# Low halves of the second-layer weights on VectorE, expert mixing on GpSimd, and 104 warm-up products

### Which function is being tuned?

```python
x = x + ffn(conv(x, cond, w9, cw, bias))         # grouped 9-tap convolution, then the FFN
x = x + router(mixed_conv(x, cond, ...))

def ffn(x):                                      # h = 2752; each weight is tiled 4 times, plus a rank-2 term
    gate = silu(lin(x, w1q, a1, b1)); up = lin(x, w3q, a3, b3)
    return lin(gate * up, w2q, a2, b2)

def mixed_conv(x, emb, ...):                     # 8 experts, 64x64 weights each
    att = softmax(mlp(emb) @ W2 + b2)            # 32 x 8
    agg_w = einsum("bk,koi->boi", att, weight[..., 0])
    agg_b = att @ bias_k
    return einsum("boi,bih->boh", agg_w, x) + agg_b[:, :, None]
# router: softmax over 64 experts, top 8, out = flat * w_sum + w_dense @ expert_bias
```

### What does the change do?

The number of warm-up products at the start goes from 27 to 80, and 12 more stand before the transposes of x's last quarter and 12 before the first convolution. GpSimd no longer makes low halves of `w2`; VectorE makes all six, slots 0 and 1 inside the last steps of the layer stage and the rest ahead of their use. `spread_attention` (which gives `attB`) moves on TensorE from behind slot 3 of the second layer to behind slot 1. The mixing goes to GpSimd, with a tree of additions in place of the reduction, and starts once `attB` is there.

```diff
-WARM = 27
+WARM = 80
+WARM_TURN = 12
-W2POOL = 3
...
@@ gpsimd
-            def split_w2(s):
-                pool.wait_ge(w2H_ok, s + 1)
-                pool.tensor_tensor(w2L[:, s], w2raw[:, s], w2H[:, s].bitcast(F32), ALU.subtract).then_inc(w2L_pool, 1)
-
-            for s in range(W2POOL):
-                split_w2(s)
+            def mixing(p):
+
+                by = attB[:, p, :].rearrange("p (k o) -> p k o", o=1).to_broadcast([P, KEXP, CH + 1])
+                if p:
+                    pool.wait_ge(agg_ok, 3 * p)
+                pool.tensor_tensor(mixed[:], mix_w, by, ALU.mult).then_inc(mixed_ok, 1)
+                pool.wait_ge(mixed_ok, 3 * p + 1)
+                pool.tensor_tensor(mixed[:, 0:4], mixed[:, 0:4], mixed[:, 4:8], ALU.add).then_inc(mixed_ok, 1)
+                pool.wait_ge(mixed_ok, 3 * p + 2)
+                pool.tensor_tensor(mixed[:, 0:2], mixed[:, 0:2], mixed[:, 2:4], ALU.add).then_inc(mixed_ok, 1)
+                pool.wait_ge(mixed_ok, 3 * p + 3)
+                for s in halves:
+                    pool.tensor_tensor(agg[s, p, s], mixed[s, 0, 0:CH], mixed[s, 1, 0:CH], ALU.add).then_inc(agg_ok, 1)
+                pool.wait_ge(agg_ok, 3 * p + 2)
+                pool.tensor_tensor(agb[:, p:p + 1], mixed[:, 0, CH:], mixed[:, 1, CH:], ALU.add).then_inc(agg_ok, 1)
+
+            pool.wait_ge(in_c, 16)
+            pool.wait_ge(attB_ok, 1)
+            pool.wait_ge(zero_agg, 1)
+            for p in range(PAIRS):
+                mixing(p)
...
@@ vector
-            def mixing(p):
-
-                w = attB[:, p, :].rearrange("p (k o) -> p k o", o=1).to_broadcast([P, KEXP, CH + 1])
-                dve.tensor_tensor(mixed[:], mix_w, w, ALU.mult).then_inc(mixed_ok, 1)
-                dve.wait_ge(mixed_ok, p + 1)
-                dve.tensor_reduce(mixsum[:], mixed[:].rearrange("p k o -> p o k"), AX.X, ALU.add).then_inc(mixsum_ok, 1)
-                dve.wait_ge(mixsum_ok, p + 1)
-                for a in range(2):
-                    s = halves[a]
-                    dve.tensor_copy(agg[s, p, s], mixsum[s, 0:CH]).then_inc(agg_ok, 1)
-                dve.tensor_copy(agb[:, p:p + 1], mixsum[:, CH:]).then_inc(agg_ok, 1)
-
...
@@ vector, end of the layer loop over i and what follows
-            split_w2(W2POOL)
-            split_h(FULL - 1)
+                if i == UP - 2:
+                    split_w2(0)
+                    split_w2(1)
+            split_w2(2)
             dve.wait_ge(att_exp, 1)
             dve.reciprocal(atts[:, 2:3], atts[:, 1:2]).then_inc(att_rs, 1)
             dve.wait_ge(att_rs, 1)
             dve.tensor_scalar(att[:], att[:], atts[:, 2:3], None, ALU.mult).then_inc(att_ok, 1)
-            for s in range(W2POOL + 1, FULL + 1):
-                split_w2(s)
+            split_h(FULL - 1)
+            split_w2(3)
+            dve.wait_ge(attB_ps, 1)
+            dve.tensor_copy(attB[:].rearrange("p n k -> p (n k)"), ps[:, 2, 0:PAIRS * KEXP]).then_inc(attB_ok, 1)
+            split_w2(4)
+            split_w2(FULL)
             dve.wait_ge(z2_ps, 1)
             dve.tensor_scalar(z2s[:], ps[:, 6, 0:TOK], SCALING, None, ALU.mult).then_inc(z2s_ok, 1)
-            dve.wait_ge(attB_ps, 1)
-            dve.tensor_copy(attB[:].rearrange("p n k -> p (n k)"), ps[:, 2, 0:PAIRS * KEXP]).then_inc(attB_ok, 1)
...
-            dve.wait_ge(attB_ok, 1)
-            dve.wait_ge(zero_agg, 1)
-            for p in range(PAIRS):
-                mixing(p)
             dve.wait_ge(ebH_ok, 1)
...
@@ tensor
             def conv(p, steps):
+                if p == 0:
+                    keep_warm(WARM_TURN, 0)
...
                 for t in range(LT):
+                    if (p, t) == (0, 6):
+                        keep_warm(WARM_TURN, 0)
...
                 for d in range(ND):
                     second(0, d, range(s, s + 1))
+                if s == 1:
+                    spread_attention()
             z2_units(range(UNITS - 2, UNITS)).then_inc(z2_ps, 1)
             router_sums()
-            spread_attention()
```

More of the change, by code:

```diff
@@ L122, in build @@
         mixed = sb("mixed", [P, KEXP, CH + 1])
-        mixsum = sb("mixsum", [P, CH + 1])
         attl = sb("attl", [NS, KEXP])
@@ L181, in build @@
             sem(n) for n in ("warm_ok", "ones_ok", "pad_ok", "zero_agg", "zero_rem", "zero_lora"))
-        mlp_ps, mlp_ok, att_ps, attl_ok, att_max, att_exp, att_rs, att_ok, attB_ps, attB_ok, mixed_ok, mixsum_ok, agg_ok = (
+        mlp_ps, mlp_ok, att_ps, attl_ok, att_max, att_exp, att_rs, att_ok, attB_ps, attB_ok, mixed_ok, agg_ok = (
             sem(n) for n in ("mlp_ps", "mlp_ok", "att_ps", "attl_ok", "att_max", "att_exp", "att_rs", "att_ok", "attB_ps", "attB_ok",
-                             "mixed_ok", "mixsum_ok", "agg_ok"))
+                             "mixed_ok", "agg_ok"))
         turned_x, xT_ok, bH_ok, BT_ok = (sem(n) for n in ("turned_x", "xT_ok", "bH_ok", "BT_ok"))
@@ L200, in build @@
             sem(n) for n in ("rem_sum", "rem_swap", "rem_all", "rem_hi", "rem_ok"))
-        w2H_ok, w2L_dve, w2L_pool, ebH_ok, eb_ok = (sem(n) for n in ("w2H_ok", "w2L_dve", "w2L_pool", "ebH_ok", "eb_ok"))
+        w2H_ok, w2L_ok, ebH_ok, eb_ok = (sem(n) for n in ("w2H_ok", "w2L_ok", "ebH_ok", "eb_ok"))
         a2_ok, hsH_ok, hsL_ok, z2_ps, z2s_ok, z2sum_ps, z2hi_ok, z2_ok, ffn_ps, x1_ok = (
@@ L252, in wait_w2 @@
         def wait_w2(eng, s):
[L254 to L257, removed]
+            eng.wait_ge(w2L_ok, s + 1)
         def x_tile(p, t):
@@ L607, in split_w2 @@
                 if s < FULL:
-                    dve.tensor_tensor(w2L[:, s], w2raw[:, s], w2H[:, s].bitcast(F32), ALU.subtract).then_inc(w2L_dve, 1)
+                    dve.tensor_tensor(w2L[:, s], w2raw[:, s], w2H[:, s].bitcast(F32), ALU.subtract).then_inc(w2L_ok, 1)
                 else:
                     dve.scalar_tensor_tensor(w2L[:, FULL + 1], w2t[:].bitcast(F32), A("wtail"), w2raw[:, FULL + 1],
-                                             ALU.mult, ALU.add).then_inc(w2L_dve, 1)
+                                             ALU.mult, ALU.add).then_inc(w2L_ok, 1)
             dve.memset(ones[:], 1.0).then_inc(ones_ok, 1)
```

### What did one profiled run look like?

One profiled execution on the slowest core, in us unless ns is written; L12 is line 12 of the kernel. 1 busy time (PEld: TensorE's weight loads), 2 busy tenths in 40 slices (PEclk: granted clock), 3 DMA queues, 4 the chain that ended last, 5 costly groups with the idle time before them and its releaser, 6 DMA issues.

```text
span 104.8 us, 1750 instructions; the slowest of 8 cores (100.4 to 104.8 us)
## 1 busy us (share of the span) xinstructions
PE 89.1 (85%) x675; PEld 73.6 (70%) x675; DVE 66.2 (63%) x137; ACT 47.5 (45%) x92; POOL 12.6 (12%) x14
## 2 busy tenths in 40 slices
PE   6533999998799999999988999999991599999740
PEld 6422676587699888998877886868670597889630
DVE  0035612539998977999999639902599900377590
ACT  5004226687597876689565669100000033712610
POOL 7000000110000000979900000000000000000000
PEclk9995579999999999999999999999999859999997
DMA  1979999999999999700000000000000000001305
GB/s 19 247 191 270 321 231 314 351 323 319 328 308 349 316 330 344 267 16 6 0 0 0 0 6 0 0 0 0 0 0 0 0 0 6 0 0 74 126 0 200
DMA packets 5295, 13.79 MB, mean 132 GB/s; under 512 B 756, under 2 KB 1656, under 8 KB 5288
## 3 DMA queue, kind: packets, MB, share of 16 engines
q1 hardware_dynamic: 5144, 13.42, 40.6%
q10 hardware_dynamic: 144, 0.26, 0.9%
HBM read 12.64 MB, written 1.05 MB: 131 GB/s over the span
## 4 chain that ended last, share of the span: by engine, by line
PE 62%; DVE 21%; DMA 7%; issue 4%; ACT 1%; SPq 1%; DVEq 1%
PE ps L812 8%; DMA xq<-xq 7%; PE ps L747 6%; PE ps L813 6%; PE ps L818 6%; PE ps L887 5%; PE ps L864 4%; DVE wL L513 4%; PE ps L866 3%; PE ps L865 3%; PE ps L852 3%; PE ps L804 2%; DVE mixsum L544 2%; DVE foldsum L535 2%; PE ps L771 2%
## 5 line engine op out<-in xcount | busy, mean ns | idle before, releaser
L812 PE MATMUL ps<-xsH,wL 128*128 128x256 f32 x88 | 24.1, 296 | 0.0
L813 PE MATMUL ps<-xsH,wH 128*128 128x256 f32 x88 | 22.7, 280 | 0.0
L812 PEld LDWEIGHTS ps<-xsH,wL 128*128 128x128 f32 x88 | 16.5, 187 | 1.4
L818 PE MATMUL ps<-xsL,wH 128*128 128x256 f32 x88 | 17.5, 279 | 0.0
L813 PEld LDWEIGHTS ps<-xsH,wH 128*128 128x128 f32 x88 | 16.6, 188 | 0.0
L818 PEld LDWEIGHTS ps<-xsL,wH 128*128 128x128 f32 x88 | 13.5, 187 | 0.0
L416 ACT ACTIVATE flT<-ps 128x512 f32<-128x512 f32 (+1 forms) x5 | 2.5, 510 | 21.6 <-PE ps L887 21.5
L391 ACT ACTIVATE hr<-ps 128x256 f32<-128x256 f32 x22 | 8.1, 380 | 9.2 <-PE ps L818 7.9
L333 POOL TENSOR_TENSOR w2L<-w2raw,w2H 128x1024 fp32r<-128x1024 f32 x3 | 9.6, 3212 | 21.3 <-ACT w2H L396 21.3
L513 DVE TENSOR_TENSOR wL<-wraw,wH 128x1024 fp32r<-128x1024 f32 x9 | 11.5, 1278 | 0.6 <-ACT wH L378 0.6
L529 DVE TENSOR_TENSOR hr<-hr,ps 128x256 f32<-128x256 f32 x22 | 8.6, 414 | 3.7 <-PE ps L818 3.7
(11 more groups left out here) (149 smaller groups left out, 143.8 us busy)
## 6 DMA issues: line engine op xcount, KB each, us to landing
wraw<-w SPq DMA_DIRECT2D x10, 512.0 KB, 11.2
w2raw<-w SPq DMA_DIRECT2D x7, 512.0 KB, 18.3
out<-fl SPq DMA_DIRECT2D x3, 256.0 KB, 2.1
pc<-packC SPq DMA_DIRECT2D x1, 596.0 KB, 11.4
xq<-xq SPq DMA_DIRECT2D x2, 264.0 KB, 6.2
xq<-xq SPq DMA_DIRECT2D x4, 132.0 KB, 7.1
wraw<-w SPq DMA_DIRECT2D x2, 256.0 KB, 8.0
ebn<-eb SPq DMA_DIRECT2D x1, 512.0 KB, 18.6
```

Source lines behind the costliest of these rows:

```text
L812: pe.matmul(bank(i, q), lo, xsH[:, f], start=(f == 0 and not last), stop=False)
L813: pe.matmul(bank(i, q), hi, xsH[:, f], start=False, stop=False)
L818: ins = pe.matmul(bank(i, q), wH[:, i % WRING, at:at + P], xsL[:, f], start=False, stop=(last and f == FT - 1))
```

### How fast was the old version?

| what | value |
|---|---|
| time, median of 3 (range) | 105.83 us (105.77 to 106.35) |
| profiled execution: time; span of its slowest core, 7 | 106.94 us; 104.8 us |
| spans of cores 0 to 7 | 102.0, 104.0, 100.7, 103.5, 101.1, 103.6, 100.4, 104.8 us |
| mean granted TensorE clock of cores 0 to 7 | 0.977, 0.947, 0.973, 0.975, 0.973, 0.976, 0.979, 0.944 |
| busy: TensorE products, VectorE, ScalarE, GpSimd | 89.1, 66.2, 47.5, 12.6 us |
| first transposes of x start (core 7) | 7.03 us |
| TensorE waits for VectorE's `hr` in the layer stage | 0.8 us |
| low half of one slot: GpSimd (3), VectorE (chain) | 3.21 us mean, 1.14 us |
| VectorE's last mixing step `agb` ends | 80.2 us |
| last product of the second layer's second part for pair 1 before `mix_turned` ends | 79.0 us |

### Did it help?

The edit saved 6.6% of the run time.

The changed kernel takes 99.0 us (median of 4 runs, 98.7 to 99.13) against 106.0 us before (105.77 to 106.35): ratio 0.9336, 95% interval 0.9307 to 0.9366. The profiled execution took 99.08 us; its slowest core, 5, has a span of 97.3 us. In some executions the cores of one die run over 1% longer than those of the other; the ratios leave these out, the medians do not, and the kernel with the filled wait was profiled in one, so only paces within a core are read from it.

The account below looks back on a forecast made before the run. TensorE was taken to bound the kernel except at three places where it waits or runs at lower clock. 2.1 + 0.8 + 3.5 = 6.4 us, up to 8.1, from 105.83 gave 97.7 to 99.4; predicted 99.0 us, range 97.5 to 101.5.

Parts of the forecast that it names:

- The wait of TensorE ahead of the products with `agg`: Second layer: mixing ends near 76 us, under TensorE's work to 79.0, so the 3.51 us wait for the residual goes.
- The time of the mixing: Mixing on GpSimd: about 975 columns per pair, some 3.2 us, with short steps 3.8 per pair; ends near 76 us.
- The clock behind the wait: Products after TensorE's wait: 16 take 3.50 us at the dropped clock; another 1.7 us saved, on two of eight cores only.
- The start: First convolution: 80 warm-ups (5.9 us) fill the gap to about 7 us; at full clock it takes 2.1 us less.
- The layer stage: Layer stage: without GpSimd's low halves (3.4 us each) beside VectorE, TensorE saves its 0.8 us wait for VectorE.
- The way it might have ended slower: Warm-ups all at 106 ns end at 9.5 us, convolution late and slow, GpSimd's mixing gains nothing: about 107.5 us; slower 0.03.

Follow-up runs that it names:

- the kernel with the filled wait: The kernel before plus 60 more warm-up products ahead of the first products with agg, mixing still late; 104.46 us against 105.84, ratio 0.9807.

### Why was the prediction right, and which terms of it were mis-sized?

The forecast was 99.0 us (97.5 to 101.5), and the kernel takes 99.0 us. That the number came out exactly is luck in part: two terms of the sum were wrong and nearly made up for each other. **The main cause** of the 7.0 us is that the expert mixing no longer stands between VectorE's last `z2` step (the rank-2 term) and the products that need its result, TensorE's products with `agg`. With the mixing moved alone, the warm-ups and GpSimd's low halves left as they were, the kernel took 100.86 us in place of 105.98: 5.1 of the 7.0 us. Some 3.4 of the 5.1 are TensorE's wait (3.5 us before, 0.1 after), most of the rest is the lower clock that it left behind.

- *The wait of TensorE ahead of the products with `agg`: forecast 3.5 us less; right.* On every core the way from the first `z2` products to these products became 3.3 us shorter. The time of the mixing was mis-sized: 9.6 us on GpSimd (65.77 to 75.32) in place of 7.6, half of it in steps that ran beside VectorE's. The product of 520 columns took 1.91 us beside VectorE making low halves and 1.05 us later, the sum of 260 columns 1.60 and 0.74 us. The estimate took one price per column from a subtraction of 1,024 columns beside VectorE (3.4 us); by it 260 columns are 0.9 us, and short steps beside VectorE cost more than that. It also left out the scores and the residual sum behind the mixing, 1.2 us from the mixing's end to the first product. It cost almost nothing because 10.7 us lay between the mixing's start and the end of the product ahead: 9.6 and 1.2 us fill them and leave TensorE idle for 0.1 us. In sum the two pairs take 9.6 us on GpSimd and took 4.8 us on VectorE; for the same product of 520 columns it is 1.05 and 0.69 us. The Trainium skill, "GPSIMD Engine Reference", section "Key points", calls VectorE about twice as fast for elementwise work; the trace agrees for the whole (2.0 times), and has 1.5 times for the product alone.
- *The clock behind the wait: forecast 1.7 us, on two of the eight cores only; wrong as to which cores, about right in size.* Only cores 1 and 7 have a low mean of the granted clock (0.947 and 0.944), and the forecast took them for the only cores with a drop. But on every core of the kernel before the granted clock is 0.84 in the mean between 76 and 86.5 us, and the 16 products with `agg` take 2.9 to 3.7 us. Cores 1 and 7 have a second drop on record at the start, which is what sets their means apart. With 60 filler products in the wait and nothing else changed, these products took 2.05 us on all cores and the kernel 104.46 us against 105.84, with the mixing as late as ever. From these products to TensorE's last one every core became 1.4 to 1.6 us shorter. So some 1.4 us belonged into the sum for every core. Before, TensorE was idle for 3.5 us, then the granted clock was 0.50 (1.2 GHz) and then 1.00 (2.4 GHz) again. The Trainium skill, "TensorE: Matmul & The Clock Gate", section "Part 1: The HAM clock gate (the 'warmup' mystery)", has the clock at half when the array has been idle; the trace agrees.
- *The start, where 80 warm-ups were to give the first convolution the full clock: forecast 2.1 us less on every slow core; mis-sized.* On core 7 the convolution did gain 2.1 us (4.50 to 2.39), but over the eight cores it had taken 2.38 to 4.54 us, so the gain was 0 to 2.2. And the warm-ups run longer than forecast: 80 take 7.44 us on core 5, not 5.9. At 106 and 57 ns from start to start that means some 55 slow ones, not 27. On the eight cores the 80 took 5.99 to 7.44 us. On core 5 the convolution therefore starts 1.2 us later than before and the second one only 0.7 us earlier. Changed alone, the warm-ups gave 0.9 us; taken out of the change, they cost it 0.7. The Trainium skill, "TensorE: Matmul & The Clock Gate", section "Wait — 56ns, not 53.3ns?", gives 106.7 and 55.6 ns for 128 columns; the trace nearly agrees, with 106 and 57.
- *The layer stage, where GpSimd's low halves hold up VectorE: forecast 0.8 us; right.* With the three low halves back on GpSimd the changed kernel took 99.77 us, 0.8 us more, and TensorE's 0.8 us wait for VectorE was there again. The same VectorE sum of 256 columns takes 2.52 us beside GpSimd's subtraction and 0.43 us without. The Trainium skill, "GPSIMD Engine Reference", section "Key points", states that GpSimd shares its SBUF interfaces with VectorE and collides with VectorE instructions that have two SBUF inputs; the trace agrees for this sum, which is of that kind, and a VectorE subtraction of 1,024 columns that had begun just ahead of GpSimd's took its usual 1.2 us.
- *The way it might have ended slower* (all warm-ups at the slow pace, mixing three times dearer, 107.5 us) asked for warm-ups that end at 9.5 us; on the worst core they ended at 8.4, and the mixing took 1.3 times what was forecast.

So the sum went wrong where it told the cores apart and at the length of the warm-ups: it had 1.4 us too little for the clock behind the wait on six cores, and 1.2 to 1.4 us too much for the start.

What the engine has to do with it: with the mixing left on VectorE but moved into its idle time under the second layer, the mixing ended at 75.26 us against 75.32, and TensorE stood idle for 0.1 us ahead of the products as well. It is the earlier place that pays. That kernel took 100.1 us all the same, 1.1 us more, all of it in the wait for the last stores (2.8 against 1.6 us); why that wait is longer stays open.

### What carries over to other kernels?

A wait of TensorE costs more than its length: look at the products right behind it, on every core, and add what they take over the same products elsewhere. A mean clock per core mixes stretches; compare it stretch by stretch before saying that a core has no drop. Work that a late product needs should start when its inputs are there, on whichever engine is idle then; how fast that engine is counts only once the margin is used up, which here it just was: TensorE stood idle for 0.1 us.

### What did the runs show of the hardware that was not expected?

At the start the granted clock and the pace of the products do not agree. In the kernel with the filled wait the windows of core 0 (us, busy time and instructions of each engine, granted clock, DMA share, GB/s) read

```profile
9.00:13.00 4.00, 3.84 (x18) 2.44 (x20) 2.03 (x6) 1.21 (x3) 0.00 (x0) 1.00 1.03 325
13.00:17.00 4.00, 4.00 (x36) 2.67 (x32) 1.25 (x4) 1.97 (x4) 0.00 (x0) 1.00 0.99 223
```

with a granted clock of 1.00 in both, but the 20 products of the first convolution, which begin at 9.16 us, take 4.51 us and those of the second, which begin at 14.69 us, 2.38 us. In the kernel before, seven of the eight cores ran the first convolution slowly (3.65 to 4.54 us), and only cores 1 and 7 have a drop on record there. So ahead of the first drop on record, the products' own time has to be read. The same holds for the first warm-ups, 106 ns each under a granted clock of 1.00.

How many of the 80 warm-ups are slow differs from core to core, 26 to 55 by their total time. So a fixed number of warm-ups can't fit all cores: without them the spans ran from 94.2 to 97.9 us, with them from 95.8 to 97.3. The metric is the slowest core, and only that makes them pay.
